# Layer 3 of a graph network kernel: ScalarE copies the running sum of the tile below, and TensorE gets four slots of credit

**Profiler page.** One profiled execution on the slowest core, in us unless ns is written; L12 is line 12 of the kernel. 1 busy time (PEld: TensorE's weight loads), 2 busy tenths in 40 slices (PEclk: granted clock), 3 DMA queues, 4 the chain that ended last, 5 costly groups with the idle time before them and its releaser, 6 DMA issues.

```text
span 6209.3 us, 124760 instructions
## 1 busy us (share of the span) xinstructions
PE 4434.2 (71%) x26532; PEld 3536.9 (57%) x26536; DVE 3649.8 (59%) x10995; ACT 1762.8 (28%) x5600; POOL 3799.6 (61%) x3352
## 2 busy tenths in 40 slices
PE   3444437999928989987677777777736777777774
PEld 2444437999918888887455555555523434444432
DVE  5555576555574444445655555555546666667675
ACT  0000000000001111111466566566623444444442
POOL 4666778720007777776488888888835555555550
PEclk6555555555555555555888888889869999999996
DMA  5777644532204332232144444444434343434340
GB/s 118 166 167 164 172 117 140 164 105 74 66 23 119 78 77 77 77 77 65 17 36 36 36 36 35 35 36 36 36 68 130 107 109 107 108 107 108 106 108 17
DMA packets 418009, 536.36 MB, mean 86 GB/s; under 512 B 87248, under 2 KB 317210, under 8 KB 417933
## 3 DMA queue, kind: packets, MB, share of 16 engines
q0 software_dynamic: 213152, 301.19, 25.6%
q10 hardware_dynamic: 71712, 108.82, 7.5%
q1 hardware_dynamic: 133069, 125.61, 6.6%
HBM read 408.30 MB, written 126.99 MB: 86 GB/s over the span
## 4 chain that ended last, share of the span: by engine, by line
PE 30%; DMA 18%; POOL 16%; issue 14%; DVE 8%; ACT 6%; ACTq 6%; SPq 1%; DVEq 0%; POOLq 0%
POOL ACCB L443 11%; DMA acc_dram<-GR,ARENA 11%; PE WIDE L596 8%; PE WIDE L766 8%; DMA ACCB<-rows_dram 6%; ACT ACCB L794 5%; POOL acc_dram L452 4%; ACTq L319 4%; PE WIDE L598 3%; PE WIDE L707 2%; PE WIDE L532 2%; PE WIDE L689 2%; DVE T L980 1%; PE WIDE L634 1%; ACTq L794 1%
## 5 line engine op out<-in xcount | busy, mean ns | idle before, releaser
L452 POOL DMA_INDIRECT acc_dram<-GR,ARENA x830 | 1284.2, 1547 | 351.4 <-ACT GR L794 221.1
L469 POOL DMA_INDIRECT ARENA<-p_dram,SRCI x830 | 795.6, 959 | 630.3 <-DVE ARENA L1487 378.8
L435 POOL DMA_INDIRECT GR<-h_dram,SRCI x830 | 885.7, 1067 | 354.1 <-issue 236.0
L443 POOL DMA_INDIRECT ACCB<-h_dram,SRCI x830 | 807.8, 973 | 276.3 <-issue 251.9
L707 PEld LDWEIGHTS WIDE<-ACCB 128*128 128x128 f32 x3320 | 546.1, 221 | 391.6 <-issue 283.1
L707 PE MATMUL WIDE<-ACCB 128*128 128x128 f32 x3320 | 598.1, 310 | 235.1 <-issue 235.1
L766 PE MATMUL WIDE<-ARENA 128*128 128x256 f32 x1660 | 576.3, 429 | 258.8 <-ACT ACCB L794 245.7
L634 PE MATMUL WIDE<-ACCB 128*128 128x128 f32 x1660 | 648.7, 495 | 123.8 <-DMA ACCB<-h_dram,SRCI 90.3
L980 DVE TENSOR_TENSOR ACCB<-iota,DLC 128x640 f32<-128x640 f32 x332 | 275.1, 829 | 697.9 <-PE WIDE L636 380.6
L1396 DVE SCALAR_TENSOR_TENSOR ACCB<-WIDE,ARENA,ACCB 128x128 f32<-128x128 f32 x1660 | 568.5, 351 | 190.7 <-ACT ACCB L892 161.6
L596 PE MATMUL WIDE<-ACCB 128*128 128x128 f32 x1660 | 642.6, 491 | 33.6 <-DVE ACCB L980 33.6
(11 more groups left out here) (313 smaller groups left out, 8080.0 us busy)
## 6 DMA issues: line engine op xcount, KB each, us to landing
ACCB<-rows_dram ACTq DMA_DIRECT2D x332, 160.0 KB
g_dram<-GR SPq DMA_DIRECT2D x166, 320.0 KB
ACCB<-g_dram ACTq DMA_DIRECT2D x166, 320.0 KB, 3.0
ARENA<-rows_dram SPq DMA_DIRECT2D x166, 160.0 KB, 3.0
GR<-h_dram,SRCI POOLq DMA_INDIRECT x830
ACCB<-h_dram,SRCI POOLq DMA_INDIRECT x830, 2.5
acc_dram<-GR,ARENA POOLq DMA_INDIRECT x830
GR<-in_attr SPq DMA_DIRECT2D x830, 16.0 KB
```

The source lines that it names most:

```text
L435: pool.indirect_dma_start(GR[:, q, :], None, h_dram[:, :], row_of(j)).then_inc(landed[q], 16)
L443: pool.indirect_dma_start(GX[:, q, :], None, h_dram[:, :], row_of(j)).then_inc(l1_landed[q], 16)
L452: pool.indirect_dma_start(acc_dram[q % NACC][:, :], bass.IndirectOffsetOnAxis(ap=SCI[:, j:j + 1], axis=0), GR[:, q, :], None, compute_op=A ...
L469: pool.indirect_dma_start(HC3[:, j % RING3, :], None, p_dram[:, :], bass.IndirectOffsetOnAxis(ap=SRCI[:, j:j + 1], axis=0)).then_inc(lande ...
```

**Starting point.**

| what | value |
|---|---|
| median of 3 runs | 6213.37 us (6211.16 to 6219.73) |
| the profiled execution | 6211.11 us; span from first to last instruction 6209.3 us |
| busy share of the span | PE 71%, PEld 57%, DVE 59%, ACT 28%, POOL 61% |
| first and last layer 3 sum product begin | 4718.4 us and 6123.1 us |
| first and last layer 3 gather begin | 4684.4 us and 6060.2 us |
| mean granted TensorE clock | 0.717 of full speed |

**Task.**

```python
row, col = (edge_index[0], edge_index[1])
msg_in = jnp.concatenate([x[row], edge_attr], axis=-1)
h = msg_in @ W1 + b1                                   # 256 wide
h = jax.nn.gelu(_layernorm(h, g1, be1), approximate=False)
msg = h @ W2 + b2
agg = jax.ops.segment_sum(msg, col, num_segments=x.shape[0])
u = jnp.concatenate([x, agg], axis=-1) @ Wu + bu
```

**Modification.** ACT's copy for slot j no longer takes slot j's own tile but the tile one below it (tile 0's slots copy tile 24's place, which the end overwrites). That tile has all its slots behind it, so the copy needs the products up to slot j - 1 alone, and PE no longer has to wait for the copy of slot j - 1: its counter starts at 4 in place of 1, so the product of slot j waits for the copy of slot j - 4. Neighbouring tiles get places in different banks (tile t in bank t modulo 5). ACT also waits for its own earlier copy, and after the last slot it copies tile 24 once.

The table of places is now three rows (PE's place, the tile that ACT copies, its place). They don't fit beside the others, so they are worked out after `slots_made` on DVE, stored in DRAM by SP after the store of `h_dram`, and loaded into the free buffer T12 when layer 3 begins.

```diff
-POSITIONS = 10
+BANKS3 = 5
+POSITIONS = 2 * BANKS3
...
+        def place_registers(engine, i, q, row):
+
+            return nc.values_load_multi_w_load_instructions(
+                places[0:1, row, bass.ds(i * RING3 + q, MS)], engines=[engine], min_val=0,
...
             sp.wait_ge(stage_done, STAGE["slots_made"])
-            for k in range(3):
+            for k in range(2):
                 sp.dma_start(slot_dram[k].rearrange("(g p) a -> p (g a)", p=P), sloti[:, k, :]).then_inc(ev("slots_stored"), 16)
...
             store_nodes(h_dram, H[:, :, :]).then_inc(ev("h0_stored"), 16)
+            for k in range(2, 5):
+                sp.dma_start(slot_dram[k].rearrange("(g p) a -> p (g a)", p=P), sloti[:, k, :]).then_inc(ev("slots_stored"), 16)
+            sp.wait_ge(ev("slots_stored"), 80)
...
             sp.wait_ge(stage_done, STAGE["l3_ready"])
+            for k in range(3):
+                sp.dma_start(places[0:1, k, :], slot_dram[2 + k].rearrange("s a -> a s")).then_inc(ev("places_loaded"), 16)
...
-                    positions[:] = tile_registers(ENG.PE, i, q, RING3, MS, 2)
+                    positions[:] = place_registers(ENG.PE, i, q, 0)
...
-            act.sem_inc(ev("l3_sums_copied"), 1)
+            act.sem_inc(ev("l3_sums_copied"), BANKS3 - 1)
...
-                    places[:] = [tile_registers(ENG.Activation, i, q, RING3, MS, row) for row in (1, 2)]
-                act.wait_ge(ev("l3_sums"), i * RING3 + q + 1 + 2 * MS)
...
+                    whence[:] = [place_registers(ENG.Activation, i, q, row) for row in (1, 2)]
+                act.wait_ge(ev("l3_sums"), i * RING3 + q + 2 * MS)
+                act.wait_ge(ev("l3_sums_copied"), i * RING3 + q + BANKS3 - 1)
...
+            act.wait_ge(ev("l3_sums"), SLOTS + 2 * MS)
+            act.wait_ge(ev("l3_sums_copied"), SLOTS + BANKS3 - 1)
+            copy(ACC3[:, NT - 1, :], SUMS[:, (NT - 1) % BANKS3 * 2 + (NT - 1) // BANKS3 % 2, :]).then_inc(ev("l3_sums_copied"), 1)
...
             made("slots_made")
+
+            link(ts1(slots[:, 4, :], slots[:, 1, :], 0.0, ALU.is_equal, float(NT), ALU.mult))
...
+            for tile, place in ((1, 3), (4, 5)):
```

More of the change, by code:

```diff
@@ L91, in gnn_stack @@
         p_dram = nc.dram_tensor("p_dram", (NPAD, ROW3), F32, kind="Internal").ap()
-        slot_dram = [nc.dram_tensor(f"slot_dram{k}", (SPAD, 1), I32, kind="Internal").ap() for k in range(3)]
+        slot_dram = [nc.dram_tensor(f"slot_dram{k}", (SPAD, 1), I32, kind="Internal").ap() for k in range(5)]
         acc_dram = [nc.dram_tensor(f"acc_dram{k}", (ACC_ROWS, D), F32, kind="Internal").ap() for k in range(NACC)]
@@ L173, in gnn_stack @@
         assert NT <= RING3 and l3r + 2 * MS * P <= SPAD * 20
+        places = T12[0:1, 0:3 * SPAD].bitcast(I32).rearrange("p (k s) -> p k s", k=3)
         W1XT = carve(T12, NT * D, 2, P)
@@ L184, in gnn_stack @@
         SCI = ARENA[:, SPAD * 20:SPAD * 21].bitcast(I32)
-        ttab = sb("ttab", [1, 3, SPAD], I32)
+        ttab = sb("ttab", [1, 2, SPAD], I32)
         iota = sb("iota", [P, P])
@@ L224, in gnn_stack @@
         jcol = sb("jcol", [P, SG])
-        slots = sb("slots", [P, 4, SG])
-        sloti = sb("sloti", [P, 3, SG], I32)
+        slots = sb("slots", [P, 6, SG])
+        sloti = sb("sloti", [P, 5, SG], I32)
         jend = carve(T12, SPAD * 5, 2, ET)
@@ L316, in fills3, with tile_registers @@
             return i * (RING3 // RING) + (q // RING + 1)
-        def tile_registers(engine, i, ahead=0, step=RING, n=RING, row=1):
+        def place_registers(engine, i, q, row):
             return nc.values_load_multi_w_load_instructions(
-                ttab[0:1, row, bass.ds(i * step + ahead, n)], engines=[engine], min_val=0,
+                places[0:1, row, bass.ds(i * RING3 + q, MS)], engines=[engine], min_val=0,
                 max_val=NT - 1 if row == 1 else POSITIONS - 1,
+                skip_runtime_bounds_check_because="the slot table is clamped to the node tiles when it is made")[1]
+        def tile_registers(engine, i, ahead=0, step=RING, n=RING):
+            return nc.values_load_multi_w_load_instructions(
+                ttab[0:1, 1, bass.ds(i * step + ahead, n)], engines=[engine], min_val=0, max_val=NT - 1,
                 skip_runtime_bounds_check_because="the slot table is clamped to the node tiles when it is made")[1]
@@ L347, in _ @@
             sp.wait_ge(stage_done, STAGE["slots_made"])
-            for k in range(3):
+            for k in range(2):
                 sp.dma_start(slot_dram[k].rearrange("(g p) a -> p (g a)", p=P), sloti[:, k, :]).then_inc(ev("slots_stored"), 16)
-            sp.wait_ge(ev("slots_stored"), 48)
-            for k in range(3):
+            sp.wait_ge(ev("slots_stored"), 32)
+            for k in range(2):
                 sp.dma_start(ttab[0:1, k, :], slot_dram[k].rearrange("s a -> a s")).then_inc(ev("slots_loaded"), 16)
@@ L521, in _ @@
             pe.wait_ge(stage_done, STAGE["a_zeros"])
-            pe.wait_ge(ev("slots_loaded"), 48)
+            pe.wait_ge(ev("slots_loaded"), 32)
             with pe.Fori(0, ITER) as i:
@@ L776, in _ @@
             pe.wait_ge(ev("l3_cleared"), 1)
+            pe.wait_ge(ev("places_loaded"), 48)
             steps3(pe, sum_step)
@@ L942, in copy_sums @@
                 if q % MS == 0:
-                    places[:] = [tile_registers(ENG.Activation, i, q, RING3, MS, row) for row in (1, 2)]
-                act.wait_ge(ev("l3_sums"), i * RING3 + q + 1 + 2 * MS)
-                copy(ACC3[:, bass.ds(places[0][q % MS], 1), :].rearrange("p a b -> p (a b)"),
-                     SUMS[:, bass.ds(places[1][q % MS], 1), :].rearrange("p a b -> p (a b)")).then_inc(ev("l3_sums_copied"), 1)
+                    whence[:] = [place_registers(ENG.Activation, i, q, row) for row in (1, 2)]
+                act.wait_ge(ev("l3_sums"), i * RING3 + q + 2 * MS)
+                act.wait_ge(ev("l3_sums_copied"), i * RING3 + q + BANKS3 - 1)
+                copy(ACC3[:, bass.ds(whence[0][q % MS], 1), :].rearrange("p a b -> p (a b)"),
+                     SUMS[:, bass.ds(whence[1][q % MS], 1), :].rearrange("p a b -> p (a b)")).then_inc(ev("l3_sums_copied"), 1)
             def gelu_step(i, q):
@@ L951, in gelu_step @@
                 copy_sums(i, q)
-            places = []
+            whence = []
             act.wait_ge(stage_done, STAGE["l3_ready"])
-            act.wait_ge(ev("slots_loaded"), 48)
+            act.wait_ge(ev("places_loaded"), 48)
             for q in range(2):
@@ L1059, in _ @@
             link(ts1(slots[:, 2, :], slots[:, 1, :], -float(P), ALU.mult))
[L1060 to L1063, removed]
             link(v.tensor_copy(sloti[:, 0:2, :], slots[:, 0:2, :]))
-            link(v.tensor_copy(sloti[:, 2, :], slots[:, 3, :]))
             made("slots_made")
+            link(ts1(slots[:, 4, :], slots[:, 1, :], 0.0, ALU.is_equal, float(NT), ALU.mult))
+            link(v.scalar_tensor_tensor(out=slots[:, 4, :], in0=slots[:, 1, :], scalar=-1.0, in1=slots[:, 4, :],
+                                        op0=ALU.add, op1=ALU.add))
+            for tile, place in ((1, 3), (4, 5)):
+                fives = stat[:, 0, 0:SG]
+                link(ts1(fives, slots[:, tile, :], float(BANKS3), ALU.is_ge))
+                for n in range(2, NT // BANKS3):
+                    link(v.scalar_tensor_tensor(out=fives, in0=slots[:, tile, :], scalar=float(n * BANKS3), in1=fives,
+                                                op0=ALU.is_ge, op1=ALU.add))
+                link(v.scalar_tensor_tensor(out=slots[:, place, :], in0=fives, scalar=-float(BANKS3), in1=slots[:, tile, :],
+                                            op0=ALU.mult, op1=ALU.add))
+                link(v.scalar_tensor_tensor(out=slots[:, place, :], in0=slots[:, place, :], scalar=2.0, in1=fives,
+                                            op0=ALU.mult, op1=ALU.add))
+                for n in (2, 4):
+                    link(ts1(stat[:, 1, 0:SG], fives, float(n), ALU.is_ge, -2.0, ALU.mult))
+                    link(tt(slots[:, place, :], slots[:, place, :], stat[:, 1, 0:SG], ALU.add))
+            link(v.tensor_copy(sloti[:, 2:5, :], slots[:, 3:6, :]))
             v.wait_ge(weights_loaded, 16 * WLOADS)
@@ L1523, in _ @@
             steps3(v, slot_step)
-            v.wait_ge(ev("l3_sums_copied"), SLOTS + 1)
+            v.wait_ge(ev("l3_sums_copied"), SLOTS + BANKS3)
             for lo, hi in ((2 * POSITIONS, NT), (POSITIONS, 2 * POSITIONS)):
```

**Predicted.** The ACT-PE copy/product loop bound layer 3 at 1.69 us a slot; POOL's 1.27 would follow. Layer 3's change of -356.5 us, with nothing for the starts, took 6211.1 to 5854.6, rounded to 5855 us; range 5835 to 5960.

**Effect.** Faster: a run takes 4.7% less time than it did.

The changed kernel takes 5921.25 us (median of 4 runs, 5918.10 to 5927.78) against 6216.55 us of the kernel before (4 runs on the same chip): a ratio of 0.953, 95% interval 0.9518 to 0.9542. The forecast was 5855 us with 5835 to 5960 as its range. The profiled execution took 5919.2 us, its span is 5917.4 us.

What follows compares the result with a forecast made beforehand.

Steps and rivals of the forecast that it cites:

- The loop goes: Layer 3: ACT's copy and PE's product wait for each other, 1.69 us a slot; after the change at most 0.96.
- POOL paces next: Layer 3 after the change: POOL's gathers, 959 ns plus 0.30 us idle, set 1.27 us a slot; chance 0.65.
- the first rival: Layer 3: PE, DVE and ACT don't interleave, 1.34 to 1.40 us a slot, time 5895 to 5970; chance 0.24.
- PE's upper bound: Layer 3: PE's busy time with the register fetch included, 1.40 us a slot, time 5967.
- POOL's own range: Whole kernel if POOL paces: 5834 us at 1.25 a slot to 5893 at 1.30 with a slower start.
- The gather's length: POOL's gather of line 469 in layer 3 keeps its mean of 959 ns.
- The tail: End of layer 3: from the last gather's start to the last product's end, taken as 30 us.
- DVE takes about 16 ns of a gather: Layer 3: gathers last 943 ns at least, 959 on the mean, with DVE busy 70%, so DVE hardly holds POOL.
- The second rival: Layer 3: DVE's two-SBUF-input line 1487 holds half of the gathers, 1.51 us a slot, time 6053; chance 0.05.
- line 435's mean: POOL's line 435 averaged 1067 ns, which alone gives 1.37 us a slot and a time of 5937.
- The start: Program start: moved slot stores cost nothing, bounds 0 and +9.2 us; about half of the earlier 28.4 us store-and-wait expected.
- The sign named for it: Program start: stores of `rows_dram` after 88 us would add to the time.

**Why the prediction was right, and where it was off.**

- **The loop goes.** Right. The copy's waits fell from 821 to 327 us and PE's wait for the copy from 244 to 0.9. The credit of four was not what gained the time: one slot gives the same, though with PE and POOL waiting again.
- **POOL paces next, at the gather's own length plus 0.30 of idle.** Right in kind: no wait on POOL is over 0.3 us, the clock stays at 1.00, and without half the gathers the pace falls to 1.179. With that, the first rival falls: its figure of 1.34 a slot, halfway to PE's upper bound, was all but measured (1.348), but it was POOL's number, not PE's. That the measured time lies in the range at all is owed to this rival: POOL's own range ended at 5893, and only the rival's share took the upper bound to 5960. That part is luck.
- **The gather's length.** This term was mis-sized. The sum took 1.27 us a slot from gathers of 959 ns; they were 1043 ns, and a slot 1.348. The last gather began at 5802.2 and not 5737.2: 65.0 us. The tail was 26 us and not 30 (-4), and what follows the last product came out 3.5 us longer. Together +65, from 5854.6 to the 5919.2 measured.
- **"DVE takes about 16 ns of a gather".** This is the reasoning that failed. The 16 ns were true, but of a kernel in which POOL often waited for DVE's own normalisation, 378.8 us in all. There the phase was such that a one-hot covered only 7 of 779 gathers from 4740 to 6050 us; those 7 lasted 1.41 us on the mean. A mean over all gathers told how often they were held, not what a hold costs. Once POOL worked without a pause, the one-hot covered 96 of 696 (4740 to 5680 us). The Trainium skill, page "SBUF — State Buffer", section "SBUF: two separate sides", has the rule that was set aside: a DVE instruction with two SBUF inputs and a GpSimd instruction that reads SBUF exclude each other. For the gathers the runs with one input in PSUM agree, 1043 ns back to 960; for DVE the changed kernel's trace doesn't, as 43 one-hots that began during a gather lasted 0.83 us on the mean, no more than 0.01 over the mean of all. The second rival was this mechanism, priced by a wait for half of the gathers (1.51 a slot) and by line 435's mean (1.37); the second price, 5937 us, was near, and its chance of 0.05 too small.
- **The start.** The term of 0 came out at +0.5 us at layer 3's first gather, but by two errors that cancel, which is luck: the stores' landing cost 20.19 us, more than the half of 28.4 that was expected, and `h_dram` was ready 5.7 us earlier, as the last weights landed in 13.57 us instead of 19.29, which the sum didn't see. That one small store less beside the weights is the reason isn't shown. The sign named for it, `rows_dram` after 88 us, is what the trace shows (88.03), but the same kernel on another chip had it at 84.85, so differences of a few us between single traces here say little.

**What to carry to other kernels.**

When a wait between two engines is removed, the engine that becomes the bound starts its work at other moments than before: its mean duration in the old trace holds the old phase, so look at the longest of its instructions (1608 ns in the earlier trace rows) and at what ran beside them, not only at the mean. Where gathers set the pace, let DVE's frequent instructions take one input from PSUM; two constant operands copied there once were worth 1.2% here. And a small store is judged by what shares the DMA queues with it at that moment: with the three stores of 3.5 KB at three places the time was the same, 0.953, and where no transfer was due it was lower than at the last of them (0.9402 for 0.9434, both with PSUM inputs).

**What was unexpected of the hardware.**

- Whether a gather is held depends on who is first. In the changed kernel, from 4740 to 5770 us, 106 gathers began 0.03 to 0.39 us behind the start of a one-hot table; they lasted 1.25 to 1.61 us and ended 0.82 us after the table did, on the mean, however far into it they had begun. A gather that began as little as 0.03 us ahead of the table was not held (the row at 5310.58), nor were five that began up to 0.01 us behind it. The 22 gathers that met an addition, one input in PSUM, and no DVE instruction with two large SBUF inputs lasted 0.942 to 0.949.
- DVE paid nothing for it: a one-hot lasts 0.82 us and a normalisation 0.48 with or without the input in PSUM.
- A store of 3.5 KB that is scattered over the partitions in pieces of four bytes took 9 to 20 us to land wherever it stood, and transfers beside it took as much: 11.88 us for a load of 5.34, 17.9 us for a gather of 2.5.
